# A GRU step on Trainium2: the sigmoid's pairs of r lie in a PSUM bank instead of SBUF

### What does this kernel compute?

```python
def cell(h, x):
    gi = x @ W_ih + b_ih
    gh = h @ W_hh + b_hh
    i_r, i_z, i_n = jnp.split(gi, 3, axis=-1)
    h_r, h_z, h_n = jnp.split(gh, 3, axis=-1)
    r = jax.nn.sigmoid(i_r + h_r)
    z = jax.nn.sigmoid(i_z + h_z)
    n = jnp.tanh(i_n + r * h_n)
    h_new = (1.0 - z) * n + z * h
    return (h_new, h_new)

x = x + _L0_cond_ref(x, cond_2048, L0_cond_Wq, L0_cond_Wo)        # attention
x = x + _L1_cond_ref(cond_2048, x, L1_cond_W_ih, L1_cond_W_hh, L1_cond_b_ih, L1_cond_b_hh)   # the GRU
```

### What was edited?

`r_pairs` of both parts, the pairs (0, sigmoid) that the scan of n reads as its first operand, moves from two SBUF tiles to columns of the PSUM tile `turned`, in which the transposed r and the scan's output `n_pre` already lie. ScalarE's sigmoid therefore reads and writes that bank, and the scan of n reads its first operand there and writes its output there. The zeros of the pairs are set by one memset on VectorE instead of two on GpSimd, ahead of the recurrence, with a semaphore of its own.

```diff
--- before.py
+++ after.py
@@ -677,7 +677,6 @@
 
 
     turned_z = [sb(f"turned_z_{p}", [P, DK, PC]) for p in range(PARTS)]
-    r_pairs = [sb(f"r_pairs_{p}", [P, B, PC, 2]) for p in range(PARTS)]
     z_triples, h_triples = ([sb(f"{g}_{p}", [P, B, PC, 3]) for p in range(PARTS)] for g in ("z_triples", "h_triples"))
 
     sums = [ps(f"sums_{i}", (P, PARTS, 512)) for i in range(2)]
@@ -686,14 +685,16 @@
 
     turned = ps("turned")
     turned_r = [turned[:, PC * DK * p:PC * DK * (p + 1)].rearrange("p (o c) -> p o c", c=PC) for p in range(PARTS)]
-    n_pre = [turned[:, PARTS * PC * DK + B * PC * 2 * p:PARTS * PC * DK + B * PC * 2 * (p + 1)]
-             for p in range(PARTS)]
+    pairs_at, pairs = PARTS * PC * DK, B * PC * 2
+    n_pre = [turned[:, pairs_at + pairs * p:pairs_at + pairs * (p + 1)] for p in range(PARTS)]
+    all_r_pairs = turned[:, pairs_at + pairs * PARTS:pairs_at + 2 * pairs * PARTS]
+    r_pairs = [all_r_pairs[:, pairs * p:pairs * (p + 1)] for p in range(PARTS)]
 
     wih, whh = pre.wih, pre.whh
     seed_n_made, h0_made, zeroed = sem("seed_n_made"), sem("h0_made"), sem("zeroed")
     opened, gi_summed, gi_made = sem("opened"), sem("gi_summed"), sem("gi_made")
     bias_made, biased, seed_in, seeded = sem("bias_made"), sem("biased"), sem("seed_in"), sem("seeded")
-    odd_set = sem("odd_set")
+    odd_set, pairs_zeroed = sem("odd_set"), sem("pairs_zeroed")
     y_made, last_y_made, y_done, y_copied, y_out = (sem("y_made"), sem("last_y_made"), sem("y_done"), sem("y_copied"),
                                                     sem("y_out"))
     sums_done, r_turned, z_turned = each("sums_done"), each("r_turned"), each("z_turned")
@@ -746,7 +747,6 @@
         pool.tensor_tensor(bias_rz[:, :], biases_rz[:, 0, :], biases_rz[:, 1, :], ALU.add).then_inc(bias_made, 1)
         for p in range(PARTS):
 
-            pool.memset(r_pairs[p][:, :, :, :], 0.0).then_inc(zeroed, 1)
             pool.memset(z_triples[p][:, :, :, 0], 0.0).then_inc(zeroed, 1)
             pool.memset(z_triples[p][:, :, :, 1], -1.0).then_inc(zeroed, 1)
 
@@ -806,7 +806,8 @@
         act.wait_ge(pre.loaded, 16 * pre.loads)
         for i in range(len(FIRST_SHARES)):
             evacuate(i)
-        act.wait_ge(zeroed, 3 * PARTS)
+        act.wait_ge(zeroed, 2 * PARTS)
+        act.wait_ge(pairs_zeroed, 1)
         act.activation(early[:, :], z_triples[0][:, 0, :, 0], ACT.Sigmoid)
         act.wait_ge(seed_n_made, 1)
         act.wait_ge(opened, 1)
@@ -817,7 +818,8 @@
         for t in range(D):
             for p in range(PARTS):
                 act.wait_ge(r_turned[p], t + 1)
-                act.activation(r_pairs[p][:, :, :, 1], turned_r[p][:, 0:B, :], ACT.Sigmoid).then_inc(pairs_made[p], 1)
+                act.activation(r_pairs[p].rearrange("p (b c i) -> p b c i", b=B, i=2)[:, :, :, 1],
+                               turned_r[p][:, 0:B, :], ACT.Sigmoid).then_inc(pairs_made[p], 1)
                 act.wait_ge(z_turned[p], t + 1)
                 act.activation(z_triples[p][:, :, :, 2], turned_z[p][:, 0:B, :], ACT.Sigmoid)
                 act.wait_ge(npre_made[p], t + 1)
@@ -838,6 +840,7 @@
         dve.wait_ge(pre.loaded, 16 * pre.loads)
         dve.wait_ge(pre.zeroed, 3)
         dve.tensor_copy(states[:, 0, :, :, :, 2], h0[:, :, :, :]).then_inc(h0_made, 1)
+        dve.memset(all_r_pairs, 0.0).then_inc(pairs_zeroed, 1)
 
         def set_hn(ring):
 
@@ -860,7 +863,7 @@
             turn(turned_z[p][:, :, :].rearrange("p o c -> p c o"), t, p, 1).then_inc(z_turned[p], 1)
             dve.wait_ge(pairs_made[p], 2 * (t + 1))
 
-            dve.tensor_tensor_scan(n_pre[p], flat(r_pairs[p]), flat(n_pairs[p][:, t, :, :, :]), 0.0,
+            dve.tensor_tensor_scan(n_pre[p], r_pairs[p], flat(n_pairs[p][:, t, :, :, :]), 0.0,
                                    ALU.mult, ALU.add).then_inc(npre_made[p], 1)
             dve.wait_ge(triples_made[p], 2 * (t + 1))
```

### What does the profiler show before the change?

One profiled execution on the slowest core, in us unless ns is written; L12 is line 12 of the kernel. 1 busy time (PEld: TensorE's weight loads), 2 busy tenths in 40 slices (PEclk: granted clock), 3 DMA queues, 4 the chain that ended last, 5 costly groups with the idle time before them and its releaser, 6 DMA issues.

```text
span 931.7 us, 42703 instructions; the slowest of 8 cores (927.4 to 931.7 us)
## 1 busy us (share of the span) xinstructions
PE 876.2 (94%) x18591; PEld 491.7 (53%) x18598; DVE 497.7 (53%) x2669; ACT 434.5 (47%) x1945; POOL 195.3 (21%) x611
## 2 busy tenths in 40 slices
PE   7698989999999999999999999999999999999997
PEld 2232365555555555555555555555555555555543
DVE  3667455555555555555555555555555555555554
ACT  1244534444444444444444444544444444444443
POOL 3587831111111121111111111111111211111111
PEclk7799999999999999999999999999999999999999
DMA  7785200000000000000000000000000000000000
GB/s 127 124 191 151 103 8 4 8 3 9 3 9 4 9 3 20 4 9 4 9 3 5 6 4 20 5 9 3 9 3 9 3 4 20 3 9 4 9 2 13
DMA packets 15919, 22.01 MB, mean 24 GB/s; under 512 B 1866, under 2 KB 12786, under 8 KB 15732
## 3 DMA queue, kind: packets, MB, share of 16 engines
q1 hardware_dynamic: 15732, 19.29, 9.2%
HBM read 9.78 MB, written 1.05 MB: 12 GB/s over the span
## 4 chain that ended last, share of the span: by engine, by line
PE 63%; DVE 13%; ACT 7%; issue 2%; DVEq 0%; ACTq 0%
PE sums L915 59%; DVE turned L854 5%; ACT z_triples L822 4%; DVE states L867 4%; DVE n_pairs L854 3%; ACT h_triples L825 3%; PE gi_sum L896 3%; DVE turned_z L854 2%; PE gi_sum L891 1%; PE y_turned L908 0%; ACT L810 0%; ACT y_rows L804 0%; ACT n_pairs L788 0%; ACT sums L799 0%; DVE y L717 0%
## 5 line engine op out<-in xcount | busy, mean ns | idle before, releaser
L915 PE MATMUL sums<-whh,states 128*2 128x192 f32 x16384 | 720.4, 326 | 28.3 <-DVE states L867 17.4
L915 PEld LDWEIGHTS sums<-whh,states 128*2 128x2 f32 x16384 | 383.7, 85 | 310.8 <-DVE states L867 128.4
L820 ACT ACTIVATE r_pairs<-turned 128x4 f32<-128x4 f32 x512 | 89.7, 175 | 372.7 <-DVE turned L854 372.7
L854 DVE STREAM_TRANSPOSE turned<-sums 128x64 f32<-128x64 f32 x512 | 130.8, 255 | 247.7 <-PE sums L915 247.7
L765 POOL COPY h_triples<-states 128x4 f32<-128x4 f32 x512 | 102.8, 201 | 674.3 <-DVE states L867 674.3
L867 DVE TENSOR_TENSOR_SCAN states<-z_triples,h_triples 128x12 f32<-128x12 f32 x512 | 93.3, 182 | 125.2 <-ACT h_triples L825 125.2
L854 DVE STREAM_TRANSPOSE n_pairs<-sums 128x64 f32<-128x64 f32 x512 | 134.0, 262 | 0.0
L822 ACT ACTIVATE z_triples<-turned_z 128x4 f32<-128x4 f32 x512 | 106.3, 208 | 36.9
L854 DVE STREAM_TRANSPOSE turned_z<-sums 128x64 f32<-128x64 f32 x512 | 106.0, 207 | 0.0
L863 DVE TENSOR_TENSOR_SCAN turned<-r_pairs,n_pairs 128x8 f32<-128x8 f32 x512 | 93.6, 183 | 0.0
L825 ACT ACTIVATE h_triples<-turned 128x8 f32<-128x8 f32 x512 | 91.2, 178 | 0.0
(11 more groups left out here) (81 smaller groups left out, 266.5 us busy)
## 6 DMA issues: line engine op xcount, KB each, us to landing
wih<-in_wih SPq DMA_DIRECT2D x4, 768.0 KB
whh<-in_whh SPq DMA_DIRECT2D x4, 768.0 KB
keys<-q_hi SPq DMA_DIRECT2D x12, 128.0 KB, 3.6
qrys<-q_hi SPq DMA_DIRECT2D x12, 128.0 KB, 3.6
x_proj<-in_x SPq DMA_DIRECT2D x4, 256.0 KB, 3.9
keys<-q_mid SPq DMA_DIRECT2D x8, 128.0 KB, 4.4
qrys<-q_mid SPq DMA_DIRECT2D x8, 128.0 KB, 4.7
x_res<-in_x SPq DMA_DIRECT2D x2, 512.0 KB, 7.2
```

The lines of the kernel that those rows point to most:

```text
L820: act.activation(r_pairs[p][:, :, :, 1], turned_r[p][:, 0:B, :], ACT.Sigmoid).then_inc(pairs_made[p], 1)
L854: return dve.transpose(out, sums[t % 2][:, p, gate * PC * DK:gate * PC * DK + PC * DK])
L915: mm = pe.matmul(sums[t % 2][DK * j:DK * j + B, p, 0:SUMS], states[:, t, k // PC, :, k % PC, 2], whh[:, k, j, p, :], start=False, stop=(k ...
```

### What were the times without the change?

| what | before |
|---|---|
| time, median of 3 (lowest to highest) | 934.79 us (933.77 to 934.83) |
| the profiled execution: its time; span of its slowest core | 933.47 us; 931.7 us |
| spans of the 8 cores | 927.4 to 931.7 us |
| TensorE busy; VectorE; ScalarE; GpSimd | 876.2 (94%); 497.7 (53%); 434.5 (47%); 195.3 us (21%) |
| TensorE's idle time just before the matmuls of the recurrence | 28.3 us |
| chain that ended last | PE 63%, DVE 13%, ACT 7%, issue 2% |
| r's sigmoid, 128x4, PSUM to SBUF, x512 | mean 175 ns |
| transpose of r, PSUM to PSUM; of z, PSUM to SBUF, x512 each | mean 255 ns; 207 ns |
| VectorE TENSOR_TENSOR 128x512, both operands and output in SBUF (`q_live<-q_live,q_hi`) | mean 693 ns |
| in the stretch of rows 1: transpose of z (part 0) | starts 603.65, 0.21 us |
| one step earlier: tanh of part 1; the seed copy behind it on ScalarE | start 602.00; start 602.07 |

### What happened to the run time?

New time over old: 0.9925, so faster.

The kernel takes 926.85 us (median of 4 runs, 925.79 to 928.37) beside 934.28 us before (4 runs): a ratio of 0.9925, 95% interval [0.9912, 0.9938]. It is 7.4 us faster. The profiled execution has a span of 926.0 us on its slowest core and 921.4 to 926.0 us over the cores (927.4 to 931.7 before), with a mean granted clock of 0.98 to 0.99 on each core in both.

The account below looks back on a forecast made before the run. The prediction took each recurrence step to end on a chain of small operations while TensorE idles; 35 ns x 256 steps is 9.0 us, counted as 7 us for TensorE-bound steps and z's transpose, giving 928 us, range 922 to 937.

Parts of the forecast that it names:

- both changed operations lie on the path: End of each recurrence step: r's sigmoid and the scan of n delay TensorE, nanosecond for nanosecond; z's sigmoid does not.
- a ScalarE spacing of 0.07 us: ScalarE has started one operation 0.07 us after another, so z's sigmoid was claimed not to hold the tanh.
- The saving of the sigmoid, 35 ns: r's sigmoid on ScalarE: a PSUM destination was claimed worth about 35 ns, giving near 140 ns.
- it counts once per step: Recurrence, chain of part 0: the sigmoid's gain was taken once in each step, 35 ns x 256 steps, 9.0 us.
- The sum: Whole kernel: 35 ns x 256 steps is 9.0 us, counted as 7 us, for a forecast of 928 us.
- The steps bound by TensorE: Roughly 50 recurrence steps with the larger filling matmuls, where TensorE itself was claimed to be the bound.
- the transpose of z would hold the scan of n: Other recurrence steps: z's transpose, ending at 603.86, may hold the scan of n for some of the gain.
- the scan pays nothing for a PSUM operand: Scan of n on VectorE: a PSUM operand was taken as free (692 ns beside 693), leaving 183 ns.
- strongest way to a slower kernel: Scan of n sharing one PSUM bank pays 48 ns, net 13 ns x 256, 3.3 us: 938 us; chance of slower 0.21.

### Why the prediction came out right, and which of its steps did not

The main cause: ScalarE's sigmoid of r takes 158 ns into PSUM where it took 175 ns into SBUF, VectorE's scan that makes n's argument (the scan of n) starts 16 ns earlier behind it, and this counts twice in each step, once for each half of the hidden vector (part 0 and part 1), because the two halves' chains of small operations run one behind the other. In the roughly 205 steps that are not bound by TensorE the step fell from 3087 to 3054 ns, and 205 x 33 ns is 6.8 us; the recurrence was measured 6.6 us shorter, and the kernel 7.4 us faster (934.28 to 926.85 us, ratio 0.9925 [0.9912, 0.9938]).

**That both changed operations lie on the path, against the chain of waits: right.** The prediction held that r's sigmoid and the scan of n set the start of the tanh, although the profile's chain puts z's sigmoid there. Between the start of z's sigmoid and that of the tanh there were 178 ns before and 159 after, with z's sigmoid at 208 ns in both; from the scan of n to the tanh there were 217 and 215. The tanh follows the scan. With z's sigmoid issued twice, ScalarE operations in a row started 113 and 96 ns apart, under the 159 that are there. In the kernel before:

```profile
603.89 0.21 ACT L822 ACTIVATE z_triples<-turned_z 128x4 f32<-128x4 f32 x1
...
604.07 0.18 ACT L825 ACTIVATE h_triples<-turned 128x8 f32<-128x8 f32 x1
```

The chain of waits still names z's sigmoid in the changed kernel:

```profile
601.04 0.21 ACT z_triples L824
601.25 0.14 ACT h_triples L827
601.39 0.02 issue
601.41 0.19 DVE states L870
```

It goes back along ScalarE's own order because z's sigmoid ends (601.25) after the tanh has started (601.20 in the timeline). Two operations that overlap on one engine do not show that the first held the second. The prediction's own support, a ScalarE spacing of 0.07 us taken from a seed copy behind a tanh, was shorter than the spacing between the two sigmoids in a row, 113 ns, and between the second and the tanh, 96 ns.

**The saving of the sigmoid, 35 ns: mis-sized, it measured 17.** The prediction took the saving of a PSUM destination from operations that read SBUF (208 ns into SBUF, 173 ns worked out for PSUM) and applied it to one that reads PSUM. Issued one by one ahead of the recurrence, a 128x4 activation takes 205 (SBUF to SBUF), 177 (SBUF to PSUM), 174 (PSUM to SBUF) and 158 ns (PSUM to PSUM). The savings do not add: a PSUM destination is worth 28 to 30 ns beside an SBUF source and 16 beside a PSUM source. So the 35 was 5 to 7 ns too much even for the operations it was taken from, and the rest of the miss is the source. It is not a matter of sharing one bank, since the same activation into another bank also took 158 ns, nor of Sigmoid against Copy, which took the same within 1 ns. The Trainium skill says in "ScalarE: Activation LUTs", under "Step-by-step: what each stage is for", that ScalarE writes PSUM with less latency than SBUF; the trace agrees, with 158 beside 174 ns.

**That it counts once per step: wrong, it counts twice.** The prediction summed 35 ns x 256 steps, with part 0 alone on the path. TensorE waits at two places in a step: for part 0's state at its first matmul, and for part 1's state at its 25th. From the 24th matmul to the 25th were 180 ns, which fell to 166, and from the last matmul of a step to the first of the next 589, which fell to 572. Part 1's chain starts with VectorE's transpose of r of part 1, and that instruction stands behind the scan of part 0's new state in VectorE's order and starts 0.10 us after it. The two chains are therefore in series. With the pairs of part 0 alone in PSUM the kernel took 930.14 us (0.9958 [0.9943, 0.9973]) and the step 3067 ns; with those of part 1 alone, 930.50 us (0.9963 [0.9948, 0.9979]) and 3068 ns; their savings in the recurrence, 3.6 and 3.1 us, add up to 6.7, beside the 6.6 of both together.

**The sum: right in size by luck, because two errors met.** One saving of 35 ns per step and two of 16.5 ns are nearly the same number. The forecast of 928 us was 1.2 us from the measured time, but a change to one part alone would have been forecast at about twice or none of its effect.

**The steps bound by TensorE: right.** The prediction expected no gain in some 50 steps in which TensorE has larger filling matmuls (input projection) to do. There are 51 steps above 3110 ns, of 3134 ns before and 3132 after. In the others the prediction feared that the transpose of z would hold the scan of n; the scan now starts 185 ns after that transpose, where it was 203, so the transpose's duration of 0.21 us was no bound.

**That the scan pays nothing for a PSUM operand: right.** It took 183 ns before and 182 after. Measured alone, its first operand in PSUM made 182 to 181 ns, the same bank as the output or another. The forecast's strongest way to a slower kernel, 48 ns for reading and writing one bank, did not come. The Trainium skill gives in "Perfetto Trace Analysis", under "Optimizing Scalar/DVE Operations", an access overhead for VectorE of about 60 ns on SBUF and 125 on PSUM. The measurement differs and decides: the scan's input in PSUM cost nothing, and its output in PSUM 7 ns (182 beside 175).

### What carries over to other kernels?

In a serial chain, first lay down from the starts and ends which operation each start really follows, and look for every place in the step where the busy engine waits: here a second chain queued behind the first on one engine doubled the saving. Take the price of an operand's placement from an operation whose other operand lies where it will lie, since the savings at the two ends did not add here. For a small ScalarE result that another engine reads at once, a free piece of PSUM is worth trying.

### What did the runs show of the hardware that was not expected?

- A 128x4 activation took 205 (207 in eleven of twelve), 177, 174 and 158 ns from SBUF to SBUF, SBUF to PSUM, PSUM to SBUF and PSUM to PSUM, and 158 into another bank as well.
- The duration of a ScalarE operation differed with how it was reached. The tanh took 178 ns where it waited for the scan of n and 158 ns where it waited for the operation ahead of it on ScalarE (z's sigmoid twice); the second z sigmoid took 192 ns where the first took 209. Thus a start that came 51 ns later behind the scan of n gave a state scan only about 30 ns later (457 ns from the scan of n to the state scan, 426 in the changed kernel with one z sigmoid).
- The start of one small ScalarE operation followed that of the one before it by 96 to 113 ns in that kernel; a seed copy followed a tanh by 74 ns in the changed kernel.
